# Sparse-attention stage of a hybrid block: output transposes moved to a step's last slot, their normalisation to the next step's first two

## Chip, cores and metric

The kernel runs on one core of a Trainium2 chip. The metric is the device time of one execution in microseconds (us). Below, TensorE is the matrix engine (PE in the profile, its weight loads PEld), VectorE is DVE, ScalarE is ACT, GpSimd is POOL and SyncE is SP.

## The reference, cut to what matters

Three residual layers over 2 x 1024 tokens of width 128: a linear attention, a gated sparse attention and a mixture of experts (the experts run twice in the kernel, before and after the sparse attention). Only the sparse attention is touched by the change. Per batch element, indexer head and its four attention heads:

```
importance = sigmoid(q_I . k_I)               # orders the keys of each query
keep       = the 32 most important keys of each query, the 4 first ones always
scores     = q . k / sqrt(8), causal, kept keys only
o          = softmax(scores) @ v              # 4 heads of 8 columns
out        = (o * sigmoid(x @ W_go)) @ W_o
```

## The kernel before

**Units and steps.** The sparse attention is cut in 64 units: 8 pairs (batch element, indexer head) times 8 tiles of 128 queries. A unit with query tile `qt` has `128 * (qt + 1)` keys. Within a pair the tiles come in the order 7, 5, 3, 1, 6, 4, 2, 0. A software pipeline runs over steps `j`. In step `j` the engines work on different units: VectorE finds the kept keys of unit `j` (`top`, eight instructions, alternately MAX8 and MATCH_REPLACE8, each over all keys); unit `j-2` has its row maxima taken (`first` and `step_up` on TensorE, `gain` on ScalarE, `row_max` on VectorE); the maxima of unit `j-3` are transposed by TensorE (`max_rows`, L1211) and copied by ScalarE (`mrows`, L905); unit `j-4` has scores, exponentials and products with the values (`scores`, `prob`, `values`), and its raw output is copied to `OT` by ScalarE at the end of the step (`take_output`, L897); unit `j-5` is finished: TensorE transposes `OT` into half of PSUM bank 7 (`finish`, L1248), VectorE takes the reciprocal of the sums (L1561) and multiplies (L1564), both in `outputs`.

**Slots.** Each step has 8 slots, and each engine's program is written out in slot order, so the order below is the order of its queue. VectorE has one `top` instruction in each slot. The row maxima of unit `j-2` come in items: four items for tiles 7 to 4 (in slots 1, 2, 4 and 5), two for tiles 3 and 2 (slots 2 and 4), one for tiles 1 and 0 (slot 5). The score blocks of unit `j-4` (one for each 128 keys) are spread over the 8 slots. The indexer product of unit `j+2` is in slot 1, `max_rows` in slot 3, `mrows` in slot 4.

**Waits between engines.** `first` of an item waits until VectorE has read the item before (`mx_read`), and `row_max` waits for `first` and `gain` of its item. `finish` waits for `OT`, for the normalisation of the unit before, and for `mrows` of unit `j-3`, as the transposed maxima lie in the same PSUM bank:

```
pe.wait_ge(ot_ready, j + 1)
pe.wait_ge(mrow_ready, 2 * min(j + 3, NU))
```

`max_rows`, which writes that bank, waits for the normalisation of the unit finished before it (L1208; `j` is here the unit of the maxima, which in step J is J-3, so the wait is for the outputs of units up to J-6):

```
if j >= LAG_ROWS:
    pe.wait_ge(o_ready, j - 2)
```

`outputs` on VectorE waits for `finish` (`ft_ready`) with its first instruction.

**The order of eight.** Since the tiles repeat every eight units, the steps do so too. In what follows "step 0" to "step 7" is the step number modulo 8, and a "round" is eight steps:

| step | keys of `top` | items of the row maxima, columns each | score blocks | first `top` in the round shown |
|---|---|---|---|---|
| 2 | 512 | 4 of 512 | 3 | 500.32 us |
| 3 | 256 | 4 of 384 | 1 | 510.82 us |
| 4 | 896 | 2 of 512 | 8 | 518.22 us |
| 5 | 640 | 1 of 512 | 6 | 528.74 us |
| 6 | 384 | 4 of 448 | 4 | 536.73 us |
| 7 | 128 | 4 of 320 | 2 | 545.48 us |
| 0 | 1024 | 2 of 384 | 7 | 552.96 us |
| 1 | 768 | 1 of 256 | 5 | 564.28 us |

Of the kernel before, what the change touches and what calls it, by code (L numbers as in the profile page):

```python
# [66 lines left out]
NU = len(UNITS)  # L67


def max_items(qt):  # L70

    half = P * (qt + 1) // 2
    n = min(512 // half, HPI)
    n = n if n != 3 else 2
    return [(h, n, half) for h in range(0, HPI, n)]
# [13 lines left out]
LAG_BIAS, LAG_MAX, LAG_ROWS, LAG_PV, LAG_OUT = 1, 2, 3, 4, 5  # L89
SLOTS8 = 2 * TOP_ROUNDS  # L90
# [3 lines left out]
def share(items, slots, r):  # L94

    return items[len(items) * r // slots:len(items) * (r + 1) // slots] if 0 <= r < slots else []
# [48 lines left out]
def hybrid_block(nc, x, Wq_a, Wk_a, Wv_a, Wo_a, W_Iq, W_Ik, gate_bias, W_q, W_k, W_v, W_gv, W_go, W_o,  # L145
                 router_w, W1, b1, W2, b2, rope_cos, rope_sin, out):
    with ExitStack() as ctx:
# [795 lines left out]
        def _(pe):  # L943
            def mm(out_, lhsT, rhs, start=True, stop=True):
                return pe.matmul(out_, lhsT, rhs, start=start, stop=stop, skip_group_check=True)  # L945
# [11 lines left out]
            for name in ("AT", "C"):  # L957
# [5 lines left out]
                for i in range(2):  # L963
                    banks = [bk.fill(pe, f"{name}{2 * i + par}") for par in range(2)]
                    for c in range(4 * i, 4 * i + 4):
                        for par in range(2):
                            r = slice(DK_A * par, DK_A * par + DK_A)
# [184 lines left out]
            def loads(pair):  # L1152
                return pair // 2 + 1

            def indexer(j):
                pair, qt = UNITS[j]
                s = pair % 2
                if j % QT == 0:
                    pe.wait_ge(staged_idx[s], 16 * IDX_DMAS * loads(pair))
                if j >= 1:  # L1160
                    pe.wait_ge(expk_ready, j)

                n = P * (qt + 1) // 2
                for half in range(2):
                    rows = slice(D_IDX * half, D_IDX * (half + 1))
                    ins = mm(PS[:, half, 0:n], IQ[s][rows, qt * P:(qt + 1) * P], IK[s][rows, n * half:n * (half + 1)])
                ins.then_inc(ld_ready, 1)

            def step_up(j, i, h0, nh, half):

                pair, qt = UNITS[j]
                s, q0, nb = pair % 2, qt * P, qt + 1
                n = MX_BASE[j] + i
                if i == 0:
                    pe.wait_ge(biasd_ready, j + 1)
                    if j % QT == 0:
                        pe.wait_ge(staged_qkv[s], 16 * QKV_DMAS * loads(pair))
                if n >= 1:
                    pe.wait_ge(gain_ready, n)
                for h in range(h0, h0 + nh):  # L1180
                    o_ = PS[:, 3, (h - h0) * half:(h - h0 + 1) * half]
                    mm(o_, ident_b[:, :], BIASD[j % 2][:, 0:half], True, False)
                    ins = mm(o_, QS[s][:, h // 2, h % 2, q0:q0 + P], KD[s][:, h // 2, 0:half], False, True)
                ins.then_inc(step_ready, 1)
# [29 lines left out]
            def scores(j, kb):  # L1214
                pair, qt = UNITS[j]
                q0 = qt * P
                if kb == 0:
                    pe.wait_ge(mrow_ready, 2 * (j + 1))
                n = KB_BASE[j] + kb
                if n >= 2:  # L1220
                    pe.wait_ge(prob_ready, n - 1)
                bank = 4 + n % 2
                mm(PS[:, bank, :], BIAS[j % BIASES][:, kb * P:(kb + 1) * P],
                   ident4_b[:, :, :].rearrange("p a q -> p (a q)"), True, False)
                for a in range(2):
                    ins = mm(PS[:, bank, 256 * a:256 * a + 256], KS[pair % 2][:, a, kb * P:(kb + 1) * P],
                             QS[pair % 2][:, a, :, q0:q0 + P], False, True)
                ins.then_inc(st_ready, 1)
# [13 lines left out]
            def finish(j):  # L1242
                pe.wait_ge(ot_ready, j + 1)

                pe.wait_ge(mrow_ready, 2 * min(j + 3, NU))
                if j >= 1:
                    pe.wait_ge(o_ready, j)
                pe.transpose(PS[:, 7, 128:256], OT[j % 2][:, :], ident[:, :]).then_inc(ft_ready, 1)  # L1248

            for j in range(-AHEAD, NU + LAG_OUT):  # L1250
                m, u = j - LAG_MAX, j - LAG_PV
                items = list(enumerate(max_items(UNITS[m][1]))) if 0 <= m < NU else []
                blocks = range(UNITS[u][1] + 1) if 0 <= u < NU else range(0)
                for r in range(SLOTS8):
                    due = share(items, 6, r)
                    if due and due[0][0] == 0:
                        step_up(m, 0, *items[0][1])
                    for i, item in due:
                        first(m, i, *item)
                    for kb in share(blocks, SLOTS8, r):  # L1260
                        scores(u, kb)
                        if kb >= 2:
                            values(u, kb - 2)
                    for i, item in due:
                        if i + 1 < len(items):
                            step_up(m, i + 1, *items[i + 1][1])
                    if r == 3 and 0 <= j - LAG_ROWS < NU:
                        max_rows(j - LAG_ROWS)
                    if r == 4 and 0 <= j - LAG_OUT:
                        finish(j - LAG_OUT)  # L1270
                    if r == 1 and j + AHEAD < NU:
                        indexer(j + AHEAD)
                for kb in blocks[-2:]:
                    values(u, kb)
            pe.wait_ge(ft_ready, NU)
# [17 lines left out]
        def _(dve):  # L1293
# [260 lines left out]
            def outputs(j, part):  # L1554
                pair, qt = UNITS[j]
                ft = PS[:, 7, 128:256].rearrange("p (h c) -> p h c", h=HPI)
                if part == 0:
                    dve.wait_ge(ft_ready, j + 1)
                    if j:
                        dve.wait_ge(o_ready, j)  # L1560
                    dve.reciprocal(rden[:, :], ft[:, :, HD]).then_inc(fin_step, 1)  # L1561
                else:
                    dve.wait_ge(fin_step, j + 1)
                    dve.tensor_tensor(OALL[:, pair, qt, :].rearrange("p (h d) -> p h d", h=HPI), ft[:, :, 0:HD],  # L1564
                                      rden[:, :].unsqueeze(2).to_broadcast([P, HPI, HD]), ALU.mult).then_inc(o_ready, 1)

            for j in range(NU + LAG_OUT):
                m = j - LAG_MAX
                items = list(enumerate(max_items(UNITS[m][1]))) if 0 <= m < NU else []
                for r in range(SLOTS8):  # L1570
                    if j < NU:
                        top(j, r)
                    if r in (5, 6) and j >= LAG_OUT:
                        outputs(j - LAG_OUT, r - 5)
                    for i, item in share(items, 6, r):
                        row_max(m, i, *item)
            dve.wait_ge(o_ready, NU)
# [51 lines left out]
```

## Time and profile before

| | us |
|---|---|
| median of 3 executions | 1042.83 (1038.7 to 1043.24) |
| the profiled execution, its own time | 1043.84 |
| its span in the profile | 1042.0 |
| TensorE busy | 725.2 (70%) |
| VectorE busy | 688.7 (66%) |
| ScalarE busy | 461.9 (44%) |
| GpSimd busy | 359.8 (35%) |

The span is what lies between the first and the last recorded instruction. The sparse attention takes the stretch from about 290 to 871 us of it; what lies before and behind is not touched by the change. In the tables of 40 slices a digit is the busy share of a slice in tenths.

### The profile page before, as it was taken

The page shows a single profiled execution, that of the slowest core. Times are in us where ns is not written, and L with a number is a line of the kernel's source. Part 1 is how long each engine was busy: PE and PEld are TensorE (multiplying, and loading weights), DVE is VectorE, ACT ScalarE, POOL GpSimd, SP SyncE. Part 2 cuts the span into 40 slices and gives each one's busy share as a digit, 9 for nine tenths or more (in the row PEclk, how much of TensorE's full clock was granted, in tenths as well). Part 3 has the DMA queues.
Part 4 walks back from the last instruction along what each step waited for, and adds up shares of the span by engine and source line. Part 5 has one row for each costly group of instructions (what it writes and reads, how often), then busy time and mean ns, then how long its engine had stood idle before and what let it go on. Part 6 is the DMA issues. An engine that isn't in the chain of part 4 may idle for free.

```text
span 1042.0 us, 18455 instructions
## 1 busy us (share of the span) xinstructions
PE 725.2 (70%) x6282; PEld 412.9 (40%) x6361; DVE 688.7 (66%) x1956; ACT 461.9 (44%) x940; POOL 359.8 (35%) x697
## 2 busy tenths in 40 slices
PE   5852796286287788787787787787887876644980
PEld 4742574132033344243343333343433434533760
DVE  3476121457898898898888889888888945681211
ACT  4310124555156566466566565664664663200120
POOL 3005001413545444544444454353444410052005
PEclk9955799587589999899999899998998998556995
DMA  8400202156600030030030210300300000002003
GB/s 263 158 1 36 66 23 70 34 194 166 153 1 2 1 66 2 1 66 2 17 50 2 42 25 2 66 1 2 65 2 1 1 2 1 1 21 78 21 27 81
DMA packets 43575, 47.19 MB, mean 45 GB/s; under 512 B 4525, under 2 KB 35093, under 8 KB 43350
## 3 DMA queue, kind: packets, MB, share of 16 engines
q1 hardware_dynamic: 41430, 41.75, 15.6%
q0 software_dynamic: 2048, 4.20, 1.3%
q8 instruction: 54, 0.88, 0.4%
q14 instruction: 43, 0.35, 0.1%
HBM read 25.78 MB, written 18.84 MB: 43 GB/s over the span
## 4 chain that ended last, share of the span: by engine, by line
PE 39%; DVE 21%; issue 12%; ACT 7%; POOL 3%; DMA 1%; SPq 0%; POOLq 0%; DVEq 0%; ACTq 0%; PEldq 0%
PE PS L945 35%; DVE arena L1539 6%; DVE top L1537 6%; ACT arena L883 3%; DVE larger L1550 2%; POOL XS L590 2%; PE PS L1248 1%; POOL XN L596 1%; ACT GAIN L891 1%; PE PS L976 1%; DVE arena L1395 1%; DVE XN L1322 1%; ACT arena L833 1%; PE PS L1211 1%; DVE arena L1487 1%
## 5 line engine op out<-in xcount | busy, mean ns | idle before, releaser
L883 ACT ACTIVATE arena<-PS 128x512 f32<-128x512 f32 x288 | 169.2, 597 | 122.4 <-PE PS L945 120.9
L1537 DVE MAX8 top<-arena 128x8 f32<-128x1024 f32 (+7 forms) x256 | 194.4, 759 | 18.1 <-POOLq L635 8.2
L945 PE MATMUL PS<-arena 128*128 128x256 bf16 (+7 forms) x896 | 189.8, 293 | 9.6 <-issue 5.3
L1539 DVE MATCH_REPLACE8 arena<-top,arena 128x1024 f32<-128x1024 f32 (+7 forms) x256 | 190.1, 742 | 0.0
L1550 DVE CUSTOM_DVE_ANT_0 larger<-PS,GAIN 128x512 bf16<-128x512 f32 (+7 forms) x256 | 109.2, 450 | 45.3 <-PE PS L945 41.6
L891 ACT ACTIVATE GAIN<-PS 128x512 f32<-128x512 f32 (+4 forms) x176 | 91.2, 518 | 77.4 <-PE PS L945 75.6
L945 PE MATMUL PS<-arena,VA 128*9 128x128 f32 x2304 | 108.7, 275 | 14.8 <-ACT arena L883 9.0
L945 PEld LDWEIGHTS PS<-arena 128*128 128x128 bf16 (+1 forms) x896 | 88.0, 112 | 48.3 <-issue 8.8
L945 PE MATMUL PS<-BIAS,ident_b 128*128 128x512 bf16 (+7 forms) x256 | 71.0, 308 | 30.5 <-DVE mx L1550 30.4
L590 POOL DMA_INDIRECT XS<-XN,pos x32 | 35.9, 1121 | 143.7 <-DVE pos L1414 135.2
L596 POOL DMA_INDIRECT XN<-YS,pos x32 | 30.4, 949 | 151.1 <-SPq L484 141.9
L945 PE MATMUL PS<-ident_b,BIAS 128*128 128x512 bf16 x210 | 82.1, 391 | 0.6 <-ACT arena L905 0.5
L945 PE MATMUL PS<-KD,arena 128*128 128x512 bf16 (+7 forms) x256 | 69.5, 303 | 12.7 <-POOL BIASD L663 12.7
L945 PE MATMUL PS<-BIASD,ident_b 128*128 128x512 bf16 (+7 forms) x255 | 69.9, 306 | 4.0 <-ACT GAIN L891 3.9
L1429 DVE TENSOR_SCALAR arena<-PS,b1T 128x320 f32<-128x320 f32 (+1 forms) x32 | 17.9, 559 | 82.7 <-PE PS L945 82.7
L673 POOL CAST mh<-mx 128x4 bf16<-128x4 f32 x64 | 12.8, 201 | 171.9 <-DVE mx L1550 171.9
L796 ACT ACTIVATE arena<-PS,b1T 128x320 f32<-128x320 f32 (+1 forms) x32 | 17.1, 534 | 119.8 <-PE PS L945 119.8
L1248 PE MATMUL PS<-ident,OT 128*128 128x128 f32 x64 | 19.7, 308 | 71.2 <-issue 69.4
L649 POOL TENSOR_SCALAR arena<-arena 128x1024 f32<-128x1024 f32 (+3 forms) x64 | 43.0, 671 | 72.8 <-DVE arena L1539 72.0
L945 PEld LDWEIGHTS PS<-arena,VA 128*9 128x9 f32 x2304 | 38.8, 89 | 71.8 <-ACT arena L883 40.9
L945 PE MATMUL PS<-big 128*128 128x128 f32 (+8 forms) x320 | 59.7, 443 | 8.3 <-ACT arena L874 8.3
L626 POOL TENSOR_SCALAR arena<-arena 128x1024 f32<-128x1024 f32 (+3 forms) x64 | 42.6, 666 | 46.9 <-ACT arena L874 41.2
(163 smaller groups left out, 1256.8 us busy)
## 6 DMA issues: line engine op xcount, KB each, us to landing
arena<-stacks SPq DMA_DIRECT2D x32, 192.0 KB
big<-idx_by_pair SPq DMA_DIRECT2D x32, 128.0 KB, 2.8
stacks<-arena SPq DMA_DIRECT2D x8, 384.0 KB, 2.6
XS<-arena SPq DMA_DIRECT2D x1, 2112.0 KB, 18.9
W1s<-in_L_ffn_W_dram SPq DMA_DIRECT2D x1, 2048.0 KB, 9.6
idx_by_pair<-big SPq DMA_DIRECT2D x4, 512.0 KB, 3.1
stacks<-arena SPq DMA_DIRECT2D x8, 256.0 KB, 3.1
arena<-XS SPq DMA_DIRECT2D x14, 128.0 KB, 2.3
```

The costliest lines, as they stand in the source:

```text
L590: pool.indirect_dma_start(out=XS[:, :], out_offset=bass.IndirectOffsetOnAxis(ap=pos[:, t:t + 1], axis=0), in_=XN[:, t, :], in_offset=None) ...
L596: pool.indirect_dma_start(out=XN[:, t, :], out_offset=None, in_=YS[:, :], in_offset=bass.IndirectOffsetOnAxis(ap=pos[:, t:t + 1], axis=0)) ...
L626: pool.tensor_scalar(kv[:, 0:w], EXPK[j % 2][:, 0:w], -FLOOR, 0.0, ALU.min, ALU.max).then_inc(key_step, 1)
L649: pool.tensor_scalar(kv, kv, TAKEN_SCALE, TAKEN_SHIFT, ALU.mult, ALU.add).then_inc(bias_step, 1)
L883: act.activation(PROB[n % 4], PS[:, 4 + n % 2, :], ACT.Exp, scale=HD ** -0.5).then_inc(prob_ready, 1)
L891: act.activation(GAIN[n % 2][:, 0:nh * half], PS[:, 3, 0:nh * half], ACT.Relu).then_inc(gain_ready, 1)
L945: return pe.matmul(out_, lhsT, rhs, start=start, stop=stop, skip_group_check=True)
L1248: pe.transpose(PS[:, 7, 128:256], OT[j % 2][:, :], ident[:, :]).then_inc(ft_ready, 1)
L1429: dve.tensor_scalar(H[g % 2][:, c, 0:n], PS[:, k, 0:n], b1T[:, FC * e + c:FC * e + c + 1], 0.0, ALU.add, ALU.max).then_inc(dve_freed, 1)
L1537: dve.max(top8[:, :], kv).then_inc(top_step, 1)
L1539: dve.match_replace(kv, top8[:, :], kv, TAKEN).then_inc(top_step, 1)
L1550: ins = dve.tensor_tensor_reduce(larger[:, cols], PS[:, 2, cols], GAIN[n % 2][:, cols], 1.0, FUTURE, ALU.add, ALU.max, mx[j % 2][:, h:h + 1])
```

## The change

`finish` is issued in slot 7 of its step on TensorE instead of slot 4. `outputs`, VectorE's two instructions for the same unit, go from slots 5 and 6 of the same step to slots 0 and 1 of the next step, and VectorE's loop gets one more step, in which it does the last unit's. No instruction is added or removed, no wait is added or removed in the text, and no buffer changes.

```
@@ TensorE
                     if r == 3 and 0 <= j - LAG_ROWS < NU:
                         max_rows(j - LAG_ROWS)
-                    if r == 4 and 0 <= j - LAG_OUT:
-                        finish(j - LAG_OUT)
                     if r == 1 and j + AHEAD < NU:
                         indexer(j + AHEAD)
+                    if r == SLOTS8 - 1 and 0 <= j - LAG_OUT:
+                        finish(j - LAG_OUT)
@@ VectorE
-            for j in range(NU + LAG_OUT):
+            for j in range(NU + LAG_OUT + 1):
                 m = j - LAG_MAX
                 items = list(enumerate(max_items(UNITS[m][1]))) if 0 <= m < NU else []
                 for r in range(SLOTS8):
                     if j < NU:
                         top(j, r)
-                    if r in (5, 6) and j >= LAG_OUT:
-                        outputs(j - LAG_OUT, r - 5)
+                    if r in (0, 1) and j >= LAG_OUT + 1:
+                        outputs(j - LAG_OUT - 1, r)
```

## Rows read from the trace of the kernel before

**Rows 1.** Waits of VectorE from 300 to 850 us, then 850 to 872: total, times, longest.

```profile
DVE larger L1550 <- PE PS L945: 39.6, 62, 2.1
DVE rden L1561 <- PE PS L1248: 24.9, 30, 1.3
...
DVE rden L1561 <- PE PS L1248: 16.9, 5, 6.0
```

**Rows 2.** Wait of TensorE before the transposes, 300 to 870 us.

```profile
PE PS L1248 <- issue: 69.4, 61, 1.4
```

**Rows 3.** Steps 4-5, 6-7, 0-1, 2-3: length, busy PE, PEld, DVE, ACT, POOL, granted clock.

```profile
518.20:536.70 18.50, 15.96 (x202) 8.64 (x202) 17.99 (x44) 12.26 (x25) 7.36 (x18) 1.00 0.52 92
536.70:553.00 16.30, 12.95 (x110) 5.80 (x110) 11.43 (x45) 10.70 (x22) 9.22 (x19) 1.00 0.01 2
553.00:573.10 20.10, 16.32 (x193) 7.88 (x188) 19.58 (x45) 12.43 (x26) 8.08 (x20) 1.00 0.01 2
573.10:591.40 18.30, 11.96 (x78) 5.09 (x80) 13.84 (x44) 8.66 (x17) 9.35 (x18) 0.81 0.00 0
```

**Rows 4.** Timeline of step 7, slots 4 and 5: start, us, engine, line, wait in brackets.

```profile
550.09 0.08 DVE L1550 DVE_READ_ACCUMULATOR2_ANT mx<- 128x1 f32 x1
...
550.32 0.73 ACT L905 COPY arena<-PS 2x256 bf16<-2x256 bf16 x2
551.15 0.30 PE L1248 MATMUL PS<-ident,OT 128*128 128x128 f32 x1 [1.20 <-issue]
...
551.49 0.18 DVE L1561 RECIPROCAL rden<-PS 128x4 f32<-128x4 f32 x1 [1.04 <-PE PS L1248]
551.76 0.49 DVE L1550 CUSTOM_DVE_ANT_0 larger<-PS,GAIN 128x320 bf16<-128x320 f32 x1
```

**Rows 5.** Timeline, VectorE, the fourth item of steps 6 and 2, behind the reciprocal.

```profile
543.61 0.62 DVE L1550 CUSTOM_DVE_ANT_0 larger<-PS,GAIN 128x448 bf16<-128x448 f32 x1 [0.20 <-PE PS L945]
...
435.09 0.69 DVE L1550 CUSTOM_DVE_ANT_0 larger<-PS,GAIN 128x512 bf16<-128x512 f32 x1 [0.67 <-PE PS L945]
```

**Rows 6.** Timeline, VectorE, slot 5 of step 5, where the reciprocal waits for nothing.

```profile
533.98 0.17 DVE L1561 RECIPROCAL rden<-PS 128x4 f32<-128x4 f32 x1
534.06 0.26 DVE L1550 CUSTOM_DVE_ANT_0 larger<-PS,GAIN 128x128 bf16<-128x128 f32 x1
```

**Rows 7.** Timeline, VectorE, the second item of step 6 in two rounds.

```profile
319.61 0.62 DVE L1550 CUSTOM_DVE_ANT_0 larger<-PS,GAIN 128x448 bf16<-128x448 f32 x1 [0.17 <-PE PS L945]
...
539.91 0.62 DVE L1550 CUSTOM_DVE_ANT_0 larger<-PS,GAIN 128x448 bf16<-128x448 f32 x1 [0.95 <-PE PS L945]
```

**Rows 8.** Timeline of TensorE near the end of the stage.

```profile
864.79 0.30 PE L1248 MATMUL PS<-ident,OT 128*128 128x128 f32 x1 [1.25 <-issue]
```

**Rows 9.** Timeline, step 3: VectorE behind its read, and `first` of the next item.

```profile
513.88 0.41 DVE L1539 MATCH_REPLACE8 arena<-top,arena 128x256 f32<-128x256 f32 x1
513.95 0.34 PE L945 MATMUL PS<-BIAS,ident_b 128*128 128x384 bf16 x1 [0.23 <-DVE mx L1550]
514.12 0.33 PE L945 MATMUL PS<-arena 128*128 128x384 bf16 x1
```

**Rows 10.** Timeline, VectorE, the first item of step 7.

```profile
546.96 0.49 DVE L1550 CUSTOM_DVE_ANT_0 larger<-PS,GAIN 128x320 bf16<-128x320 f32 x1 [0.80 <-PE PS L945]
```

**Rows 11.** Timeline, TensorE, steps 1 and 2: `max_rows`, transposes, `step_up`, second `first`.

```profile
564.12 0.28 PE L1211 MATMUL PS<-ident_b,mh 128*128 128x128 bf16 x2
566.19 0.30 PE L1248 MATMUL PS<-ident,OT 128*128 128x128 f32 x1 [1.02 <-issue]
...
569.53 0.38 PE L945 MATMUL PS<-KD,arena 128*128 128x512 bf16 x1
...
575.21 0.61 PE L945 MATMUL PS<-BIAS,ident_b 128*128 128x512 bf16 x1 [2.13 <-DVE mx L1550]
```

**Rows 12.** Two rounds, from step 2's row maxima to the next; columns as in rows 3.

```profile
355.60:428.40 72.80, 56.77 (x571) 27.36 (x580) 62.99 (x176) 44.05 (x90) 33.99 (x73) 0.97 0.13 24
428.40:503.20 74.80, 58.80 (x571) 27.92 (x580) 63.03 (x176) 44.16 (x90) 34.02 (x74) 0.93 0.13 24
```

More of the change, by code:

```diff
@@ L1268, in _ @@
                         max_rows(j - LAG_ROWS)
-                    if r == 4 and 0 <= j - LAG_OUT:
-                        finish(j - LAG_OUT)
                     if r == 1 and j + AHEAD < NU:
                         indexer(j + AHEAD)
+                    if r == SLOTS8 - 1 and 0 <= j - LAG_OUT:
+                        finish(j - LAG_OUT)
                 for kb in blocks[-2:]:
@@ L1565, in outputs @@
                                       rden[:, :].unsqueeze(2).to_broadcast([P, HPI, HD]), ALU.mult).then_inc(o_ready, 1)
-            for j in range(NU + LAG_OUT):
+            for j in range(NU + LAG_OUT + 1):
                 m = j - LAG_MAX
@@ L1572, in _ @@
                         top(j, r)
-                    if r in (5, 6) and j >= LAG_OUT:
-                        outputs(j - LAG_OUT, r - 5)
+                    if r in (0, 1) and j >= LAG_OUT + 1:
+                        outputs(j - LAG_OUT - 1, r)
                     for i, item in share(items, 6, r):
```

## The prediction

> **What bounds the kernel now.** I read the page first, for where the sparse attention lies (about 290 to 871 us, 64 steps), then the waits of VectorE and of TensorE in that stretch, then the timelines of all rounds side by side. The waits say that two engines hold each other up: VectorE waits for the transposes L1248 24.9 us in 30 places before 850 us, and 39.6 us for other matmuls [rows 1]; TensorE stands still 69.4 us in front of the same transposes, at 61 of 64 units [rows 2]. The profile calls that idle time "issue", as it can't name a releaser. The timeline can: in step 7 the transposes start at 551.15, right behind ScalarE's two copies L905, which end at 551.05, although `OT` had been copied a step ago [rows 4]. So `finish` in slot 4 waits for `mrows`, issued one slot earlier from the same bank, and all of TensorE's queue waits with it.
>
> The busy times by pairs of steps say where that hurts [rows 3]. In steps 4-5 VectorE is busy 17.99 of 18.50 us and in steps 0-1 19.58 of 20.10: it sets the time there, and TensorE's stand in front of L1248 is free. In steps 6-7 it is busy 11.43 of 16.30, in steps 2-3 13.84 of 18.30. There an item of row maxima is handed over in nearly every slot, and VectorE waits. It works some 63 us in a round of 72.8 [rows 12]; that is the floor that a better order of TensorE could reach.
>
> **The change part by part.** The instructions stay; only places in two queues change.
>
> *The wait for L905 goes.* In slot 7 `mrows` of slot 4 is long over. What TensorE had queued behind the stand in slot 4 is the fourth item's `first`, which could start as soon as VectorE has read the third item: at 550.17 in step 7 (550.09 and 0.08), but it started behind 551.15 [rows 4]. VectorE stood 1.04 us for the transposes there, as its reciprocal lay in slot 5 ahead of the fourth item's `row_max`. All 30 such waits go: 24.9 us [rows 1]. In steps 2 and 6 a second wait follows, for the late `first`: 8 of 0.20, 4 of 0.25, 3 of 0.67 us, together 4.6 us (the first and the last kind stand in [rows 5]). That goes too.
>
> *The reciprocal leaves an exposed place.* Behind a wait it holds the next `row_max` up by 0.27 us (551.49 to 551.76) [rows 4]; where nothing waits, by 0.08 (533.98 to 534.06) [rows 6]. In the 15 places of steps 3 and 7 this gives 15 x 0.19 = 2.9 us; in the 15 others part of it is in the second wait already, and I take nothing.
>
> *TensorE comes earlier to step 6.* In steps 4 and 5 its stands of about 1 us each are free today, but they make it reach step 6 late: the second item's `first` lies behind the indexer product, and VectorE waits 0.95 us for it. In the first round, where nothing held TensorE up in step 4, the same wait is 0.17 [rows 7]. Six rounds show 0.92 to 0.95, so 6 x 0.78 = 4.7 us.
>
> *The end of the stage.* From 850 us on VectorE has almost nothing to do and waits for TensorE (16.9 us, [rows 1]). Three stands of 1.0 to 1.25 us and one of 0.46 lie there (the largest: [rows 8]); 3.7 us, of which I take 3, as ScalarE's 0.73 us of L905 still holds up the exponential behind it.
>
> *What comes in its place.* The fourth item becomes bound by the hand-over. In step 3 VectorE's read ends at 513.88, `first` starts 0.07 later and ends at 514.45, 0.57 us behind the read, while VectorE has only one MATCH_REPLACE8 of 0.41 in between [rows 9]: a new wait of about 0.2. In step 7 the instruction in between is shorter, in steps 2 and 6 longer; 31 places at 0.18 are 5.5 us (bounds: 0, and 0.3 each, 9 us).
>
> *The two instructions in slots 0 and 1.* They cost VectorE's queue 0.08 us or a little more each, as before. In steps 3 and 7 they now come ahead of a wait that hangs on TensorE alone (0.80 us in step 7 [rows 10]) and vanish in it: 15 x 0.17 = 2.5 us gained. Those waits themselves stay: the indexer product sits ahead of the second `first`, and is not moved. `outputs` must find the transposes done: they are issued before the last blocks of values of the step before, and VectorE has a MAX8 of the new step first. Nearest to late is step 6 to 7, with some 0.3 us to spare, and a wait there would come out of the 0.80.
>
> *A wait that moves.* `max_rows` in slot 3 waits for the normalisation of the unit finished last, which was done in slots 5 and 6 of the step before and now comes in slot 1 of its own. In steps of four items TensorE is held to VectorE's slot 1 anyway by `first`. In step 1 it isn't. There `max_rows` ran at 564.12 [rows 11]; without step 0's stand of about 1 us TensorE comes at 563.1. VectorE needs 8.8 us for the eight slots of step 1 (564.28 to 573.1), 1.1 a slot, so it is through slot 1 at 566.5. TensorE then stands 3.4 us. Behind it are 4.8 us of work up to the `step_up` that opens step 2 (564.12 to 569.91, less the 1.02 of the old stand) [rows 11]: ready at 571.3. VectorE wants the first item of step 2 at about 574.5 (it had read it when `first` started at 575.21). So this wait is hidden by 3 us, less 1 us for `gain` and `first`. In step 5 the same arithmetic gives a wait under 1 us.
>
> *The granted clock.* After its idle 2.13 us ahead of 575.21 TensorE runs at the lower of its two levels, 1.2 GHz: a matmul of 512 columns takes 0.61 us, against 0.38 at 2.4 GHz [rows 11]; the mean grant of steps 2-3 is 0.81 [rows 3]. A round in which this lasts longer took 74.80 instead of 72.80 us [rows 12]; three of seven do. The new wait in step 1 is longer than that idle, and part of the idle of step 2 moves there. Bounds: the low level ends before step 2, then it gets cheaper by up to 1 us a round, 8 us in all; or it lasts, and the 4.8 us become up to 9.6: ready at 576.1, 1.6 us late and 1 us of hand-over more, 8 x 2.6 = 21 us lost. I take 0, since today's idle of the same round is as long in sum and is followed by the low level as well.
>
> The Trainium skill ("TensorE: Matmul & The Clock Gate", Part 1) says that the gated state is the default and only sustained activity of TensorE releases it, which speaks against gathering short stands into one long one; by it the sum would be nearer to the bad bound, and it is the second rival's mechanism. The trace agrees as far as the 0.81 goes.
>
> Sum: 24.9 + 4.6 + 2.9 + 4.7 + 3.0 - 5.5 + 2.5 = 37.1 us. Against the profiled execution's 1043.84 us that is 1006.7. This execution is 1.0 us above the median of the runs shown, so I forecast 1006.
>
> **The rivals.**
> 1. *The stand changes its name.* TensorE stops in front of the fourth `first` for `mx_read` or `gain` almost as long, and VectorE's wait becomes one for L945. For it: 62 hand-overs already end in such a wait [rows 1]. Against it: in step 7 the read is over 0.98 us before the transposes start [rows 4]. Then only the end of the stage and the exposed reciprocal pay: 3.0 + 2.9, some 1038.
> 2. *The clock takes part of it back.* The long stand in step 1 leaves TensorE at 1.2 GHz into step 2, and its first items come late: 2.0 us (the price of rows 12) to 2.6 us in each of 8 rounds, so 1006.7 + 16 to 21, or 1023 to 1028. For it: 2.13 us of idle are enough today; against it: 3 us of slack.
> 3. *Slower.* The stand of `max_rows` in step 1 keeps TensorE at 1.2 GHz through all of steps 2 and 3. Those have 11.96 us of busy TensorE at a mean grant of 0.81 [rows 3], some 9.7 at full and 19.4 at half clock, against VectorE's 13.84: 5.6 us longer than VectorE in each round, and 2.6 at the entry; 8 x 8.2 = 66 us, so 1073. It decides from 37.1 / 8 = 4.6 us a round. Against it: today the low level ends within steps 2 and 3 in every round, since both are dense with matmuls.
>
> **How the numbers follow.** Forecast 0.77, rival 1 0.05, rival 2 0.13, rival 3 0.05. The forecast's own bounds: 8 us better by the clock and 5.5 by the hand-over gives 993; 3.5 worse by the hand-over, 4.7 without the gain in step 6 gives 1015. To hold 8 in 10 the range goes to 995 below and into rival 2 above, 1021. A change of under 0.5% (5.2 us) can't be told from none here. Faster takes the forecast, rival 2 and a third of rival 1: 0.91; within 0.5% the rest of rival 1 and an edge of rival 3: 0.04; slower 0.05.
>
> **What would show it.** Right: TensorE's idle time ahead of the transposes near nothing; VectorE's wait of L1561 gone, with waits of 0.1 to 0.3 us in front of the fourth items; step 6's second item at 0.2 instead of 0.95; TensorE idle 3 to 4 us ahead of L1211 in step 1; a round of about 68 us. Wrong: waits of L1561 for L1248 in slot 0, or `row_max` of step 2 waiting over 1 us for its first item with a grant of 0.5 around it, would mean that the clock or the late `max_rows` eats the gain.

## The result, and the profile after

| | before | after |
|---|---|---|
| median of 4 executions | 1042.65 us (1038.7 to 1043.24) | 993.12 us (992.23 to 996.77) |
| the profiled execution, its own time | 1043.84 us | 996.77 us |
| span of the profile | 1042.0 us | 994.9 us |
| stage, from the first MAX8 over 256 keys to the first sum into `XN` behind it | 292.04 to 870.78 = 578.74 us | 294.47 to 823.51 = 529.04 us |

The ratio is 0.9539 [0.9506, 0.9573]: 49.5 us less, where 37 were forecast, and 993 lies below the range of 995 to 1021. All of it is in the stage that the change touches, which is 49.7 us shorter. The profiled execution of the new kernel came to that stage 2.4 us later than the one of the kernel before, so between the two profiled executions only 47.1 us are seen. A second profiled execution of the new kernel, told below, began the stage at 290.54, needed 529.28 us for it and took 991.23 us in all.

The page's waits of the new kernel, first VectorE from 300 to 803.2 us (the steps in which it has `top` to do), then VectorE in the end of the stage (803.2 to 824), then TensorE from 300 to 870 us; columns: total, times, longest.

```profile
DVE larger L1550 <- PE PS L945: 24.2, 49, 0.9
...
DVE rden L1561 <- PE PS L1248: 7.7, 5, 2.6
...
PE PS L1211 <- DVE XNT L1564: 28.6, 14, 3.3
PE PS L945 <- DVE mx L1550: 26.5, 51, 1.5
```

Against [rows 1] the wait of L1561 for L1248 is gone from the rounds and 7.7 us of 16.9 are left of it at the end. Against [rows 2] the stands ahead of L1248 are gone but for one of 0.5 us; a stand ahead of `max_rows` (L1211) has come in its place, 28.6 us in 14 places, twice a round, and it costs almost nothing, as will be seen.

The timeline of step 7, which answers to [rows 4]: start, duration, engine, line, and the wait in brackets.

```profile
668.41 0.08 DVE L1550 DVE_READ_ACCUMULATOR2_ANT mx<- 128x1 f32 x1
668.48 0.28 DVE L1539 MATCH_REPLACE8 arena<-top,arena 128x128 f32<-128x128 f32 x1
668.55 0.31 PE L945 MATMUL PS<-BIAS,ident_b 128*128 128x320 bf16 x1 [0.28 <-DVE mx L1550]
668.63 0.73 ACT L905 COPY arena<-PS 2x256 bf16<-2x256 bf16 x2
669.03 0.49 DVE L1550 CUSTOM_DVE_ANT_0 larger<-PS,GAIN 128x320 bf16<-128x320 f32 x1 [0.28 <-PE PS L945]
669.47 0.30 PE L1248 MATMUL PS<-ident,OT 128*128 128x128 f32 x1
```

The fourth item's `first` starts 0.07 us behind the read of the third (668.48 to 668.55) while ScalarE is still copying (L905, until 669.36). `row_max` starts at 669.03, 0.55 us behind the end of that read; before, it was 1.59 us (550.17 to 551.76). The transposes follow at 669.47 and wait for nothing.

The other waits of VectorE, in order: second item of step 6; first and second item of step 7; second and fourth item of step 3 (its first item waits for nothing).

```profile
658.93 0.62 DVE L1550 CUSTOM_DVE_ANT_0 larger<-PS,GAIN 128x448 bf16<-128x448 f32 x1 [0.17 <-PE PS L945]
...
665.27 0.49 DVE L1550 CUSTOM_DVE_ANT_0 larger<-PS,GAIN 128x320 bf16<-128x320 f32 x1 [0.76 <-PE PS L945]
...
666.90 0.49 DVE L1550 CUSTOM_DVE_ANT_0 larger<-PS,GAIN 128x320 bf16<-128x320 f32 x1 [0.93 <-PE PS L945]
...
701.18 0.56 DVE L1550 CUSTOM_DVE_ANT_0 larger<-PS,GAIN 128x384 bf16<-128x384 f32 x1 [0.64 <-PE PS L945]
...
703.67 0.56 DVE L1550 CUSTOM_DVE_ANT_0 larger<-PS,GAIN 128x384 bf16<-128x384 f32 x1 [0.19 <-PE PS L945]
```

They answer to [rows 7] (0.95, now 0.17 in every round), [rows 10] (0.80, now 0.76) and [rows 9] (the wait of about 0.2 forecast for the fourth item of step 3 is 0.19). The 0.93 of step 7's second item, behind the indexer product, stays.

TensorE in steps 1 and 2, which answers to [rows 11]: `max_rows`, the matmul behind it, two later ones of 512 columns, and step 2's second `first`.

```profile
683.74 0.37 PE L1211 MATMUL PS<-ident_b,mh 128*128 128x128 bf16 x2 [3.35 <-DVE XNT L1564]
683.91 0.63 PE L945 MATMUL PS<-ident_b,BIAS 128*128 128x512 bf16 x1
...
687.45 0.39 PE L945 MATMUL PS<-ident_b,BIAS 128*128 128x512 bf16 x1
...
689.80 0.38 PE L945 MATMUL PS<-arena 128*128 128x512 bf16 x1
...
692.45 0.39 PE L945 MATMUL PS<-BIAS,ident_b 128*128 128x512 bf16 x1 [0.46 <-DVE mx L1550]
```

Here is what the forecast did not see. The stand of 3.35 us comes as forecast (3.4). The matmul behind it takes 0.63 us, as at 1.2 GHz; but at 687.45 the same form takes 0.39 again. When step 2's second item comes, TensorE has been idle for 0.46 us instead of 2.13, and its `first` takes 0.39 instead of 0.61. The windows of step 1 and of step 2 say the same, the mean grant last but two: 0.80 and 1.00. In the kernel before, the window of step 2 had 0.69 (0.56 to 0.84 in its seven full rounds, 0.70 in the mean), and its step 3 had 1.00 in all of them.

```profile
681.50:690.20 8.70, 6.22 (x71) 2.94 (x72) 8.46 (x22) 3.46 (x8) 4.84 (x10) 0.80 0.00 1
690.20:698.70 8.50, 6.98 (x53) 2.84 (x55) 8.19 (x23) 5.25 (x11) 5.29 (x10) 1.00 0.01 2
```

That window of the kernel before:

```profile
573.07:584.20 11.13, 7.33 (x49) 3.07 (x49) 8.36 (x22) 4.56 (x9) 5.24 (x10) 0.69 0.00 1
```

The grants of 0.80 and 1.00 stand in four of the new kernel's seven full rounds. In the other three the low level lasts longer in step 1 (grant 0.61), and VectorE waits 0.53 to 0.75 us for step 2's second item, though step 2 itself has a grant of 1.00; this is one of them:

```profile
343.93:352.65 8.72, 6.24 (x67) 2.83 (x68) 8.48 (x22) 2.78 (x6) 4.86 (x10) 0.61 0.01 2
```

```profile
356.25 0.69 DVE L1550 CUSTOM_DVE_ANT_0 larger<-PS,GAIN 128x512 bf16<-128x512 f32 x1 [0.75 <-PE PS L945]
```

Two rounds of the new kernel, to be held against [rows 12]: 67.15 and 67.81 us, VectorE busy 62.4 of them.

```profile
420.50:487.65 67.15, 57.06 (x571) 27.06 (x580) 62.35 (x176) 44.19 (x91) 34.16 (x74) 0.97 0.14 27
622.40:690.21 67.81, 58.15 (x582) 27.46 (x584) 62.36 (x177) 44.90 (x92) 34.15 (x74) 0.97 0.15 27
```

The length of each step, worked out from the start of its first MAX8 to that of the next step's, mean of the full rounds, shows where the 49.7 us lie. The forecast's terms are split by step with the waits of [rows 1] and [rows 5] as they fall in each: of the 24.9 us of waits for the transposes 7.3 lie in step 2, 5.3 in step 3, 4.1 in step 6 and 8.3 in step 7.

| step | before | after | gain, all rounds | forecast |
|---|---|---|---|---|
| 2 | 11.12 (10.50 to 11.70) | 8.73 (8.47 to 9.18) | 16.7 | 7.3 + 3.0 (second wait) - 1.3 (hand-over) = 9.0 |
| 3 | 7.73 (7.39 to 8.18) | 6.52 | 8.5 | 5.3 + 1.3 (reciprocal) + 1.2 (outputs) - 1.3 = 6.5 |
| 6 | 8.74 (edge rounds 7.93, 8.09) | 7.30 | 10.1 | 4.1 + 1.6 (second wait) + 4.7 - 1.4 = 9.0 |
| 7 | 7.48 | 6.50 | 7.8 | 8.3 + 1.5 (reciprocal) + 1.4 (outputs) - 1.4 = 9.8 |
| 0, 1, 4, 5 | 11.32, 8.79, 10.52, 7.99 | 11.25, 8.72, 10.45, 7.92 | 2.0 | 0 |
| end of the stage, behind the last MAX8 | 24.14 | 20.29 | 3.9 | 3.0 |
| sum | | | 49.0 | 37.3 |

0.7 us of the 49.7 lie in the first step 3, ahead of the first transposes, so the change did not make them. Of the 12 us beyond the forecast 7.7 are in step 2, which ran in part at the low clock, and 2.0 in step 3. That one ran at full clock, but it took 8.18 us behind the three longest steps 2 (11.70 us) and 7.39 to 7.40 behind the others: it pays for step 2's lateness.

### The profile page after: what moved, and what is told of

Its sections match the earlier page's. It is cut to its first block, busy times and chain, and to the rows that moved or that the text cites. A ratio compares the mean times of both kernels' runs of the same rounds, so it can differ in the third digit from the quotient of the medians.

```text
span 994.9 us, 18455 instructions
## 1 busy us (share of the span) xinstructions
PE 725.2 (73%) x6282; PEld 412.7 (41%) x6361; DVE 684.4 (69%) x1956; ACT 462.2 (46%) x940; POOL 361.1 (36%) x697
## 4 chain that ended last, share of the span: by engine, by line
DVE 36%; PE 27%; issue 9%; ACT 5%; POOL 4%; DMA 1%; SPq 0%; POOLq 0%; DVEq 0%; ACTq 0%; PEldq 0%
PE PS L945 25%; DVE arena L1539 14%; DVE top L1537 8%; DVE larger L1550 7%; POOL XS L590 2%; POOL XN L596 1%; ACT GAIN L891 1%; PE PS L976 1%; DVE arena L1395 1%; PE PS L1248 1%; DVE XN L1322 1%; ACT arena L833 1%; DVE arena L1487 1%; DVE rden L1561 1%; DVE arena L1485 1%
## 5 line engine op out<-in xcount | busy, mean ns | idle before, releaser
L1537 DVE MAX8 top<-arena 128x8 f32<-128x1024 f32 (+7 forms) x256 | 194.4, 760 | 16.9 <-POOLq L635 8.0
L945 PE MATMUL PS<-arena 128*128 128x256 bf16 (+7 forms) x896 | 187.8, 292 | 9.9 <-issue 5.3
L945 PE MATMUL PS<-arena,VA 128*9 128x128 f32 x2304 | 111.0, 280 | 5.5 <-ACT arena L883 5.1
L945 PE MATMUL PS<-BIAS,ident_b 128*128 128x512 bf16 (+7 forms) x256 | 68.2, 298 | 32.4 <-DVE mx L1550 32.4
L945 PE MATMUL PS<-KD,arena 128*128 128x512 bf16 (+7 forms) x256 | 67.3, 294 | 12.7 <-POOL BIASD L663 12.7
L945 PE MATMUL PS<-BIASD,ident_b 128*128 128x512 bf16 (+7 forms) x255 | 67.9, 297 | 7.1 <-ACT GAIN L891 7.1
L945 PE MATMUL PS<-W2s,arena 128*128 128x128 f32 (+1 forms) x384 | 57.1, 294 | 0.0
```

The costliest lines, as they stand in the source:

```text
L1537: dve.max(top8[:, :], kv).then_inc(top_step, 1)
```

## The experiments

The theory: the waits went as forecast, and what was missed is the price of the low clock in step 2 (and of its lateness in step 3), which the kernel before paid in every round. The new kernel has the low clock in step 1, where TensorE has time to spare. The main rival: the order of the queue alone did it, and the clock is worth little. In every table below the times are medians, and the ratio is that to the kernel before on the same chip.

**One half of the change each.** In the first kernel only units finished in steps 2, 3, 6 and 7 have the new places, in the second only those of steps 0, 1, 4 and 5.

```
-                    if r == SLOTS8 - 1 and 0 <= j - LAG_OUT:
+                    if r == (SLOTS8 - 1 if j % 8 in (2, 3, 6, 7) else 4) and 0 <= j - LAG_OUT:
                         finish(j - LAG_OUT)
...
-                    if r in (0, 1) and j >= LAG_OUT + 1:
+                    if r in (0, 1) and j >= LAG_OUT + 1 and (j - 1) % 8 in (2, 3, 6, 7):
                         outputs(j - LAG_OUT - 1, r)
+                    if r in (5, 6) and LAG_OUT <= j < NU + LAG_OUT and j % 8 not in (2, 3, 6, 7):
+                        outputs(j - LAG_OUT, r - 5)
```

> The new places hold only in the steps with four items (2, 3, 6, 7); in steps 0, 1, 4, 5 the transposes stay in slot 4 and the outputs in slots 5 and 6. Theory A (the surplus over the forecast comes from the granted clock: the long stand moves out of step 2 into step 1): here max_rows of step 1 finds the outputs done as before, so TensorE still stands about 2.1 us ahead of the second item of step 2, the grant there is 0.5 and VectorE waits 0.5 and 0.35 to 0.7 us behind it; the second item of step 6 keeps its 0.95. Gain: the 24.9 + 4.6 + 2.9 + 2.5 us of the direct terms less some 4 of new hand-over, 31 us, about 1011. Rival B (the surplus belongs to the four-item steps themselves, the clock is no part): those terms and the surplus of some 10 us too, 1001 or less, and no low clock in step 2.

> The complement: the new places hold only in steps 0, 1, 4, 5, where VectorE has no idle time before. Theory A: step 6's second item falls from 0.95 to about 0.2 (4.7 us), the stand of 3.3 us appears in step 1, the low clock falls into step 1 and step 2 runs at 2.4 GHz (about 8 us), the end of the stage gives 2: some 15 us gained, 1028. Rival B (no part for the clock): 4.7 + 2 = 7 us, 1036. If VectorE's full steps hide everything, 1042.

| | us | ratio [95%] |
|---|---|---|
| new places in steps 2, 3, 6, 7 | 1007.22 | 0.9646 [0.9632, 0.9659] |
| new places in steps 0, 1, 4, 5 | 1023.25 | 0.9817 [0.9803, 0.9830] |

The first half gains 36 us and lies between its two forecasts (1011 and 1001). Its TensorE still idles 2.13 us in step 2, and the low level still follows in that step (grant 0.81 or 0.82 in six of seven rounds, 0.66 in one). In three of the seven rounds it is there at once, as in the first line below; in the other four that matmul still took 0.39 us. Step 6's second item still waits 0.96 us, since TensorE is held up in steps 4 and 5. The last line is one of its steps 2.

```profile
561.67 0.61 PE L945 MATMUL PS<-BIAS,ident_b 128*128 128x512 bf16 x1 [2.13 <-DVE mx L1550]
...
528.11 0.62 DVE L1550 CUSTOM_DVE_ANT_0 larger<-PS,GAIN 128x448 bf16<-128x448 f32 x1 [0.96 <-PE PS L945]
```

```profile
490.55:499.90 9.35, 6.89 (x50) 2.92 (x49) 8.15 (x21) 4.56 (x9) 5.25 (x10) 0.82 0.00 0
```

Its step 2 takes 9.32 us in the mean and step 3 6.57. That is 1.80 and 1.16 less than before, 12.6 and 8.1 us in seven rounds, where the forecast's terms for these steps give 9.0 and 6.5. So 5.2 of the 9.7 us that steps 2 and 3 gained beyond the forecast are already here, with the low level still in step 2, only shorter (mean grant 0.79 against 0.70). The rest, 4.5 us, comes only when the other half is added: step 2 goes on from 9.32 to 8.73.

The second half gains 20 us, 5 more than forecast, though not one of the waits for the transposes in steps 3, 6 and 7 is touched. From 300 to 800 us its waits show both the old stand of TensorE and the new one:

```profile
DVE rden L1561 <- PE PS L1248: 19.5, 28, 1.0
...
PE PS L1248 <- issue: 35.9, 28, 1.4
PE PS L1211 <- DVE XNT L1564: 27.0, 13, 3.3
```

With the stand in step 1 its step 2 runs at full clock (grant 1.00 in all seven rounds) and needs 9.39 to 10.07 us instead of 10.50 to 11.70. A forecast by waits alone gives this half only step 6's 4.7 us and a part of the end. The halves add up to 56 us, more than the whole: step 2 alone gains 12.6 us in the one, 10.4 in the other and 16.7 in both, as each takes waits away that the other would too.

**The price of the low clock in the kernel before.** Nine matmuls of 512 columns fill TensorE's idle time in step 2 of the kernel *before*. They write a bank that the next scores overwrite, so no result changes.

```
+                    if j % 8 == 2 and 8 < j < NU and r == 2:
+                        n = KB_BASE[u]
+                        pe.wait_ge(prob_ready, n - 1)
+                        for _ in range(9):
+                            mm(PS[:, 4 + n % 2, :], ident_b[:, :], ident4_b[:, :, :].rearrange("p a q -> p (a q)"))
                     for i, item in due:
                         first(m, i, *item)
```

> The kernel before, with nine idle-time matmuls of 512 columns ahead of the second item of step 2 in the seven rounds from step 10 on (their results are overwritten; nothing else changes). TensorE is idle 2.1 us there, nine of them take 1.9 us at full clock. Theory A: the grant stays 1.0, first of the second item takes 0.6 us instead of 1.0, VectorE's waits of 0.52 and 0.35 to 0.7 us shrink to 0.1 or nothing, the three rounds of 74.8 us become 72: 7 x 0.9 + 3 x 2 = about 11 us gained, 1032. Rival B: the grant is no bound, the matmuls only fill idle time: 1042 (or some us more, if they run into the item).

1028.57 us, ratio 0.9861 [0.9842, 0.9879]: work that nothing uses makes the kernel before 14.8 us faster (forecast: 11). The fill, the second `first` behind it, and the window of step 2:

```profile
496.98 2.12 PE L945 MATMUL PS<-ident_b 128*128 128x512 bf16 x9
499.18 0.39 PE L945 MATMUL PS<-BIAS,ident_b 128*128 128x512 bf16 x1
```

```profile
497.04:506.33 9.29, 7.56 (x59) 3.16 (x58) 8.26 (x22) 4.45 (x9) 5.24 (x10) 1.00 0.01 2
```

The matmuls behind the fill take 0.39 instead of 0.61 us; step 2 goes from 11.12 to 9.30 us and step 3 from 7.73 to 7.39, which over seven rounds is 15.1 us. VectorE's wait for the transposes in step 2 falls to 0.52 us and the second wait to 0.25:

```profile
503.70 0.18 DVE L1566 RECIPROCAL rden<-PS 128x4 f32<-128x4 f32 x1 [0.52 <-PE PS L1248]
...
504.14 0.69 DVE L1555 CUSTOM_DVE_ANT_0 larger<-PS,GAIN 128x512 bf16<-128x512 f32 x1 [0.25 <-PE PS L945]
```

In the kernel before, these two were 7.3 and 3.0 us in seven rounds; here 3.6 and 1.8. So 4.9 of the 15.1 us had been in the forecast already, booked as waits for the transposes; 10.2 had not.

**Filling the new stand.** The new kernel with 14 such matmuls ahead of `max_rows` in step 1; then with 8 more in step 2; and the new kernel unchanged once more, on another chip.

```
+                    if j % 8 == 1 and 8 < j < NU and r == 3:
+                        n = KB_BASE[u] + 2
+                        pe.wait_ge(prob_ready, n - 1)
+                        for _ in range(14):
+                            mm(PS[:, 4 + n % 2, :], ident_b[:, :], ident4_b[:, :, :].rearrange("p a q -> p (a q)"))
                     if r == 3 and 0 <= j - LAG_ROWS < NU:
                         max_rows(j - LAG_ROWS)
```

> The changed kernel, with fourteen such matmuls (3.0 us at full clock) in the 3.35 us of idle time ahead of max_rows in step 1, seven rounds. Theory A: the grant stays 1.0 in step 1; what TensorE does there is hidden anyway, so the time changes only by the waits of 0.5 to 0.75 us in step 2 of three rounds: 0 to 2 us gained, 991 to 993. Rival C (the low clock in step 1 still costs, as TensorE comes late to step 2): more than 4 us gained, 989 or less. If the idle time then moves back ahead of step 2's second item and the grant falls there, 998 to 1003.

> The changed kernel with both idle stretches filled: fourteen overwritten matmuls ahead of max_rows in step 1 and eight ahead of step 2's second item. The run with step 1 alone filled came out at about 999, with 1.85 us of idle time and a grant of 0.5 in step 2. Theory A: with both filled the grant is 1.0 through steps 1 and 2, no wait above 0.2 us is left in step 2, and the time is the changed kernel's less the 0.5 to 0.75 us of its three bad rounds: 990 to 993. Rival (the matmuls themselves delay step 2, and this made the 999): 999 or more.

> The changed kernel itself, once more beside them: 993 by its earlier runs, 990 to 997; step 2 at 8.5 us in the rounds where the low grant stays in step 1, and about 9.1 where it reaches into step 2.

| | us | ratio [95%] |
|---|---|---|
| step 1 filled | 999.43 | 0.9580 [0.9566, 0.9593] |
| steps 1 and 2 filled | 992.07 | 0.9510 [0.9486, 0.9534] |
| new kernel again | 992.54 | 0.9520 [0.9501, 0.9539] |

Filling the stand of step 1 alone makes the kernel some 6 us slower. A gain of 0 to 2 us had been forecast, or 998 to 1003 us if the idle time and the low level came back in step 2, and they did. The stage of the profiled execution is 5 us longer. TensorE now runs at 2.4 GHz through step 1, is done sooner, and idles 1.85 us in step 2 instead of 0.46. In the first of the seven rounds the clock stays up behind that, and in the six others it falls. The first line is that one round, the two others are one of the six:

```profile
352.99 0.39 PE L945 MATMUL PS<-BIAS,ident_b 128*128 128x512 bf16 x1 [1.85 <-DVE mx L1555]
...
488.17 0.61 PE L945 MATMUL PS<-BIAS,ident_b 128*128 128x512 bf16 x1 [1.85 <-DVE mx L1555]
...
489.24 0.69 DVE L1555 CUSTOM_DVE_ANT_0 larger<-PS,GAIN 128x512 bf16<-128x512 f32 x1 [0.52 <-PE PS L945]
```

Step 2 takes 8.48 us in the round in which the clock stays up (grant 1.00) and 9.37 to 9.58 us in the six in which it falls (0.82); the other steps stay as they were. So the same kernel, with the same idle time, is about 1 us a round slower by the clock alone. It also shows what keeps TensorE busy until step 2: of the 2.13 us of idle time in the kernel before, the later `max_rows` takes 0.28 and the slow matmuls of step 1 another 1.39. With both places filled, step 2 takes 8.48 us in all rounds and a round 67.15, at a grant of 1.00:

```profile
417.56:484.69 67.13, 61.54 (x606) 28.52 (x602) 62.34 (x176) 44.06 (x91) 33.99 (x74) 1.00 0.13 27
```

Against 8.73 that is all that the low clock still costs the new kernel: 0.25 us a round in the mean, some 2 us, and the medians of the last two rows don't tell them apart.

**The same distance from `mrows`, without the stand.** `finish` in slot 5, behind the fourth `first`, and `outputs` in slots 6 and 7 of the same step.

```
-                    if r == SLOTS8 - 1 and 0 <= j - LAG_OUT:
+                    if r == 5 and 0 <= j - LAG_OUT:
                         finish(j - LAG_OUT)
...
-            for j in range(NU + LAG_OUT + 1):
+            for j in range(NU + LAG_OUT):
...
-                    if r in (0, 1) and j >= LAG_OUT + 1:
-                        outputs(j - LAG_OUT - 1, r)
+                    if r in (6, 7) and j >= LAG_OUT:
+                        outputs(j - LAG_OUT, r - 6)
```

> The transposes in slot 5 (behind the fourth item's first) and the outputs in slots 6 and 7 of the same step, so that the wait of max_rows for the outputs doesn't move into step 1. Theory A (the forecast missed the clock, which the moved wait puts right): TensorE's stand in front of the transposes is 0 to 0.4 us, VectorE's waits for them are gone as in the changed kernel, but TensorE is idle 2.1 us ahead of step 2's second item in each round and mostly at 1.2 GHz behind it, with VectorE's waits of 0.5 us there: 5 to 8 us slower than the changed kernel, 998 to 1001. Rival B (the clock is no part of it): within 2 us of the changed kernel, 993 to 996.

1007.06 us, ratio 0.9664 [0.9636, 0.9692], so 14 us behind the new kernel, and slower than either forecast. In step 2 it idles 2.13 us as the kernel before does, and the low level follows in every round (grant 0.81 or 0.82, once 0.65). It is there at once in three of the seven rounds, of which the slowest is shown, and a little later in the other four:

```profile
490.77 0.61 PE L945 MATMUL PS<-BIAS,ident_b 128*128 128x512 bf16 x1 [2.13 <-DVE mx L1550]
```

```profile
491.84 0.69 DVE L1550 CUSTOM_DVE_ANT_0 larger<-PS,GAIN 128x512 bf16<-128x512 f32 x1 [0.52 <-PE PS L945]
...
494.62 0.69 DVE L1550 CUSTOM_DVE_ANT_0 larger<-PS,GAIN 128x512 bf16<-128x512 f32 x1 [0.68 <-PE PS L945]
```

The stage of the profiled execution is 10.0 us longer than the new kernel's: step 2 holds 0.6 a round (mean 9.31 against 8.73), step 3 0.3, step 7 0.2 and step 4 0.1, while step 6 is 0.1 shorter, together 7.5 us; the end of the stage holds 2.6 (22.9 against 20.29). The other 4 us of the 14 lie outside the stage or between executions. So the clock's part of this difference is at most the 6 us of steps 2 and 3. That the gain of 35 us is near the forecast's 37 is partly luck: step 2 gained 12.7 us here where the forecast had 9.0, step 7 6.3 where it had 9.8.

**The wait that stays in step 7.** The indexer product lies ahead of the second `first` and costs 0.93 us there. Two kernels move it, with the exponential behind it, to slot 2 and to slot 3 in all steps; three more move it to slot 5, in steps 3 and 7 (alone, and with both fills) and in step 7 only (with both fills). The slot of `expk`, the exponential on ScalarE, is changed in the same way; two of the edits on TensorE:

```
-                    if r == 1 and j + AHEAD < NU:
+                    if r == 2 and j + AHEAD < NU:
                         indexer(j + AHEAD)
...
+                    if r == (5 if j % 8 in (3, 7) else 1) and j + AHEAD < NU:
                         indexer(j + AHEAD)
```

> The changed kernel with the indexer product of unit j+2 (TensorE) and its exponential (ScalarE) in slot 2 instead of slot 1. Theory: VectorE's waits of 0.93 us (step 7) and 0.64 us (step 3) for the second item are the indexer product in front of its first; in slot 2 the product lies behind it, and two top instructions cover it. Both waits fall to 0.1 to 0.3: (0.7 + 0.4) x 8 = 9 us gained, 984. Rival: the product's lateness comes out elsewhere (keys late for top, or a third item late): no gain, 993.

> The same with the indexer product and its exponential in slot 3, where no item is due and max_rows stands behind which TensorE waits in step 1. By the same theory the waits of steps 7 and 3 go as in slot 2, 984; in step 1 the product (0.5 us) comes ahead of or behind the 3.35 us stand at no cost. Rival: GpSimd's keys come one slot later again and are late for top in the short steps: some 0.5 us in each round, 988.

> The changed kernel with the indexer product and its exponential in slot 5, behind the fourth item, in steps 3 and 7 alone (a step of 10 to 11 us follows either); in the other steps in slot 1 as before. Theory: VectorE's waits for the second item (0.93 us in step 7, 0.64 in step 3) are the indexer product ahead of its first, and no other item comes behind it now; step 7 takes 5.8 instead of 6.5 us and step 3 6.1 instead of 6.5: 8 x 1.1 = 9 us gained, 984 to 985. Rival: as in slots 2 and 3 the product is late somewhere else (TensorE late in step 0 or 4, keys late): 993 or more.

> The same with the idle stretches of steps 1 and 2 filled by overwritten matmuls (14 and 8). Theory of the clock: step 2 takes 8.48 us in all rounds; against the run without them it gains only what that one still loses to a low grant in step 2, 0 to 5 us. Rival (filling costs): slower than it.

> The changed kernel with both idle stretches filled (steps 1 and 2) and the indexer product in slot 5 in step 7 alone. From the step table of the run with steps 3 and 7: step 7 goes from 6.50 to 5.98, step 0 from 11.25 to 11.46, steps 3 and 4 stay at 6.52 and 10.45; step 2 stays at 8.48 if its 8.80 there came from step 3's and 7's products together. A round of 66.8 instead of 67.15: 2.5 us, and 1 to 2 from the filled stretches: 989 to 990, which this measurement can hardly tell from the changed kernel's 993. Rival: step 2 is 8.80 again, a round of 67.15, 992.

| | us | ratio [95%] |
|---|---|---|
| slot 2 | 1011.58 | 0.9710 [0.9688, 0.9732] |
| slot 3 | 1010.04 | 0.9691 [0.9669, 0.9712] |
| slot 5 in steps 3 and 7 | 996.07 | 0.9546 [0.9525, 0.9568] |
| the same, both fills | 994.91 | 0.9540 [0.9521, 0.9559] |
| slot 5 in step 7, both fills | 992.44 | 0.9523 [0.9508, 0.9538] |

In slots 2 and 3 the second item's wait in step 7 does fall, from 0.93 to 0.33, but the product now lies ahead of the third item's `first`, which had not waited:

```profile
468.54 0.49 DVE L1550 CUSTOM_DVE_ANT_0 larger<-PS,GAIN 128x320 bf16<-128x320 f32 x1 [0.33 <-PE PS L945]
...
470.65 0.49 DVE L1550 CUSTOM_DVE_ANT_0 larger<-PS,GAIN 128x320 bf16<-128x320 f32 x1 [1.02 <-PE PS L945]
```

Step 7 goes from 6.50 to 6.93 us, step 6 from 7.30 to 8.11 (a wait of 0.70 in the same way) and step 2 from 8.73 to 8.95, while step 3 gives back 0.1. A round takes 68.74 us instead of 67.39, some 9.5 of the 17 to 19 us. Most of the rest lies in the first round, where matmuls of 448 columns still take 0.58 us, as at the low level: with the product in slot 2, step 6 takes 10.95 us there instead of 7.30, with 2.92 us of waiting for its third item, and step 2 10.85 instead of 8.80 to 9.23. Both kernels came out 26 to 28 us above their forecast. The third item is late, as the rival of the slot 2 kernel had it, but at a far larger cost than its 993.

In slot 5 the waits shrink (0.93 to 0.33 in step 7, 0.64 to 0.25 in step 3): step 7 takes 5.98 us instead of 6.50 and step 3 takes 6.13 instead of 6.52. It comes back elsewhere. Step 4 grows from 10.45 to 11.00, as ScalarE is now late with the `gain` of its first item, and step 0 from 11.25 to 11.46:

```profile
641.29 0.42 DVE L1550 CUSTOM_DVE_ANT_0 larger<-PS,GAIN 128x256 bf16<-128x256 f32 x1 [0.44 <-ACT GAIN L891]
```

The last kernel leaves step 3 alone and keeps step 4 at 10.45, but step 2 goes from 8.48 to 8.81 and step 0 to 11.46. So its round is 67.16 against the 67.15 of the kernel with both fills alone: 0.52 gained in step 7, 0.54 given back. None of the five is measurably faster than the new kernel. The first and the last of the three in slot 5 came out as their rivals said. In the middle one step 2 took 8.81 us in every round and not the 8.48 of its forecast, and the 1.2 us by which it is faster than the first can't be told from noise.

## Why the forecast was wrong: the clock's term

The mechanism of the waits, the sign and the places were right; the size was 12 us short, and one term, the granted clock, made most of it. By the forecast's own steps:

- **The wait for L905 goes, with the second wait: 24.9 + 4.6.** Right. No wait of L1561 for L1248 is left ahead of 803 us, and no second wait in steps 2 and 6.
- **The exposed reciprocal, 2.9, and step 6's second item, 4.7.** Right. The wait of [rows 7] is 0.17 in all rounds; the half that leaves steps 4 and 5 as they were still has 0.96, and so the cause is shown too.
- **The end of the stage, 3.0.** Measured 3.9.
- **New hand-over waits, -5.5.** 0.28 in step 7 and 0.19 in step 3, none in steps 2 and 6: 0.47 a round, 3.6 in all. The forecast was 1.9 too dear; it gave steps 2 and 6 the 0.18 though their instruction in between is longer.
- **The outputs vanish in a wait of steps 7 and 3, +2.5.** Wrong. Those waits fell from 0.80 to 0.76 (first item of step 7) and from 0.73 to 0.64 (second item of step 3), not by 0.17. In step 3 the first item waits for nothing, so the two instructions make VectorE's read of it later, and with it the second `first`; for step 7 no run shows why. Of the 2.5 us some 1 came: 1.5 are missing. In their place came 0.07 us in each of the four steps in which VectorE waits for nothing, 2.0 us, which was not in the sum.
- **The wait that moves.** Right to 0.1: a stand of 3.35 us in step 1 (forecast 3.4) and one of 0.75 in step 5 (forecast under 1), both hidden but for the 0.25 us a round of the slow matmuls behind the first.
- **The granted clock, taken as 0.** This is the step that failed: "I take 0, since today's idle of the same round is as long in sum and is followed by the low level as well." The idle stretches did keep near their sum (1.02 and 2.13 us became 3.35 and 0.46), and the low level did follow. But the place decides. In step 2 VectorE waits for the slow matmuls. In step 1 TensorE is ahead, by the 1.85 us of idle time that the kernel with step 1 filled shows behind it; slow matmuls there mostly use that up, and leave 0.46 us or nothing of the next idle stretch. The forecast had both facts, the slack (3 us, less 1) and the move of "part of the idle of step 2", and didn't put them together.

How much that is: steps 2 and 3 gained 9.7 us beyond their forecast (7.7 + 2.0). The fill in the kernel before says how much of its time hung on the low clock: 15.1 us in its rounds, 4.9 of which the forecast had already booked as waits, so 10.2 were in no term, against a bound of 8 for the clock. The 9.7 come in two parts. With the new places in the four-item steps alone 5.2 came, the low level still in step 2 but shorter; what shortens it there was not tested. The other 4.5 came when the other half moved the idle stretch to step 1 (counted in this order; the halves overlap), and 1.8 more are still paid (step 2 at 8.73 in the mean against 8.48). The bound of 1 us a round has no working beside it but the 2.0 us between the two rounds of [rows 12]. Those compare a round with more of the low level to one with less, and both have it; the price of having it at all is 2.1 us a round in the kernel before, as the fill shows.

At full clock, in turn, the waits alone account for these two steps. From the fill in the kernel before to both fills in the new one step 2 goes from 9.30 to 8.48 us, where waits of 0.52 and 0.25 had stood, and step 3 from 7.39 to 6.52, 6.1 us in seven rounds against the 6.5 of the forecast. So most of the 9.7 us hangs on the clock; 1.3 of it is the hand-over wait that the forecast gave step 2 and that did not come.

The other case that the forecast had for the clock, which lost 16 to 21 us, came true only in small. In three of seven rounds the low level lasts through most of step 1 (grant 0.61 instead of 0.80), TensorE comes late to step 2's second item, and VectorE waits 0.53 to 0.75 us for it; the forecast's case had 2.0 to 2.6 us in every round. The Trainium skill ("TensorE: Matmul & The Clock Gate", Part 1: The HAM clock gate) says that activity sets the clock and idleness drops it, and the trace agrees: 0.63 us for 512 columns behind the 3.35 us stand, 0.39 once TensorE had been working again. The forecast weighed that against the change, as a loss; what it meant depended on who waits for TensorE in that step. That the wait of L1561 would only change its name did not come true either: 0.19 to 0.28 us are left of it.

Left open: why the low level lasts longer in those three rounds, in which step 2 takes 8.9 to 9.2 us and not 8.48 (with both fills it is 8.48 in all), and why it did not fall behind 1.85 us in one round of the kernel with step 1 filled. Single steps 4 that are 1 to 3 us longer, in a few rounds of some kernels (13.3 us once instead of 11.0, with the indexer product in slot 5 of steps 3 and 7), have no cause that was tested. The 0.07 us of the four steps without waits was only seen; the kernel with the outputs in slots 6 and 7 has it too in steps 0, 1 and 5.

## What to carry to other kernels

When an engine's idle stretch is followed by a low clock, price that stretch in the kernel as it is, by asking who waits for the slow instructions; a short wait of another engine just behind it may be the clock's and not the queue's, and a wait and a low clock in one step can cost more together than each alone. An edit that moves idle time of TensorE from a step in which it is late to one in which it is early can be worth much of that price, even if its idle time in sum stays; here 4.5 us came that way, and 1.8 stayed. And before an instruction is moved past a wait, see which item's matmul it will lie in front of next: of the six kernels that put the indexer product or the transposes in another place from here, two of them with fills beside it, none gained.

## What was not expected of the hardware

- 2.13 us of idle TensorE in the kernel before were followed at once by matmuls at half clock in all seven full rounds (0.56 to 0.61 us for 512 columns against 0.38), 1.85 us in the new one with step 1 filled in six of seven; behind 0.46 us they ran at 0.39. With the new places in the four-item steps alone, the same 2.13 us were followed at once by the low level in three rounds and later in the step in four.
- Nine matmuls of 512 columns that nothing reads, 2.12 us in all in each of seven rounds, took 14.8 us off a kernel of 1043 us.
- VectorE's reciprocal and product of the outputs together seem to cost 0.07 us less in slots 0 and 1 than in slots 5 and 6, where neither place has a wait; nothing but the place was seen to differ, and why was not tested.
